# Chunked linear attention with MoE: half of the head pairs crossed between partition halves, keys scaled by ACT out of PSUM

### Which function is being tuned?

```python
q, k, v = silu(causal_conv(xn @ W.T))          # each (4, 1024, 16, 64)
k = k / norm(k)
alpha, beta = sigmoid(xn @ Wa.T + ba), sigmoid(xn @ Wb.T + bb)
def step(S, (kt, vt, qt, at, bt)):             # S: 64x64 for each batch and head
    upd = vt - at * (S @ kt)
    S = clip(at * S + bt * outer(upd, kt), -5, 5)
    return S, S @ qt
out = x + (y * silu(xn @ Wg.T + bg)) @ Wo.T + moe(xn)
```

### What does the change do?

For the upper four head pairs, the two heads trade halves of the partitions in q, k and v (by the order in which weights, taps and gates are loaded). Products that lead from these to values, scores and states go across (`crossed`): rows of one half into output partitions of the other. The loops of the crossed groups take pairs in the order 0, 4, 1, 5, ... (`FOURS`), lower and upper pairs writing different PSUM banks. Four results now lie as halves of two banks each (`region`, `cell`): values and keys with y in banks 1 and 2, z and the state sum in banks 3 and 4. The gates go to banks 6 and 7. Waits are added where two groups now share banks. Keys are turned one slot later, after `cum`; ACT copies them in 8 activations with a scale each, and the multiply on POOL (`end_keys`) goes. On DVE the key peaks move behind the residual. The cut diff leaves out loads and semaphore counts.

```diff
+        C_AT, Y_AT, Z_AT, S_AT = (1, 0), (1, 256), (3, 0), (3, 256)
+        region = lambda at: PS[:, at[0]:at[0] + 2, at[1]:at[1] + 256]
+        cell = lambda at, half, hp: ps[at[0] + hp // 4][head[half], at[1] + hp % 4 * CK:at[1] + hp % 4 * CK + CK]
+        crossed = lambda hp, h: 1 - h if hp >= HP // 2 else h
+        FOURS = [hp for m in range(HP // 2) for hp in (m, m + HP // 2)]
...
             def keys_queries(f):
...
-                for hp in range(HP):
+                if f - LATE >= 1:
+                    pe.wait_ge(gate_ready, 4 * ((f - LATE - 2) // B + 1))
+                for hp in FOURS:
...
-            def turn_keys(f, z):
-                if ok(z + 1):
-                    pe.wait_ge(nvc_ready, z + 2)
+            def turn_keys(f, c):
+                if ok(c):
+                    pe.wait_ge(yc_ready, c + 1)
+                if f - LAG + 1 >= 0:
+                    pe.wait_ge(nvc_ready, f - LAG + 2)
...
             def turn_values(z, f):
...
-                    pe.wait_ge(kt_copied, done)
+                    pe.wait_ge(kd_ready, done)
                     pe.wait_ge(km_ready, done)
...
             def chain_z0(c):
...
                 if c >= 2:
                     pe.wait_ge(w_ready, c - 1)
+                    pe.wait_ge(s_ready, c - 1)
-                for hp in range(HP):
+                for hp in FOURS:
...
+            def chain_y_state(c):
+                pe.wait_ge(kgqg_ready, c + 1)
+                if c >= 1:
+                    pe.wait_ge(yc_ready, c)
+                pe.wait_ge(nvc_ready, min(c + 3, NCH))
+                for hp in FOURS:
+                    for h in range(2):
+                        last = mm(cell(Y_AT, crossed(hp, h), hp), st[head[h], bat(c), hp, :], qg[head[h], c % RING, hp, :],
+                                  start=(hp % 4 == 0), stop=False, skip_group_check=True)
+                last.then_inc(ys_ps, 1)
...
                 if ok(f + 1):
                     cum(f + 1)
+                if ok(f - 1):
+                    turn_keys(f - 1, c - 1)
                 if ok(c):
                     double1(c)
...
                 if ok(c):
+                    chain_y_state(c)
                     chain_s(c)
-                    chain_y(c)
-                if ok(f):
-                    turn_keys(f, z)
-
+                    chain_y_new(c)
...
-                fn(gb[:, f % 2, :, :], by_hp(E_BANK), ACT.Exp).then_inc(gb_ready, 1)
+                fn(gb[:, f % 2, 0:HP // 2, :], by_hp(E_BANK)[:, 0:HP // 2, :], ACT.Exp)
+                for h in range(2):
+                    last = fn(gb[head[h], f % 2, HP // 2:HP, :], by_hp(E_BANK)[head[1 - h], HP // 2:HP, :], ACT.Exp)
+                last.then_inc(gb_ready, 1)
...
             def copy_keys(f):
                 act.wait_ge(kt_ps, f + 1)
...
-                fn(kd[:, f % RING_KD, :, :], by_hp(C_BANK), ACT.Copy).then_inc(kt_copied, 1)
+                act.wait_ge(gam_ready, f + 1)
+                for hp in range(HP):
+                    last = fn(kd[:, f % RING_KD, hp, :], ps[C_AT[0] + hp // 4][:, hp % 4 * CK:(hp % 4 + 1) * CK], ACT.Copy,
+                              scale=gam[:, f % 2, hp, CK - 1:CK])
+                last.then_inc(kd_ready, 1)
...
                 if ok(f + 1):
                     decays(f + 1)
+                if ok(f - 1):
+                    copy_keys(f - 1)
                 if ok(c):
                     halves1(c)
...
             def key_peaks(f):
-                dve.wait_ge(kt_copied, f + 1)
-                d.tensor_reduce(col3(kmax, f), by_hp(C_BANK), AX.X, ALU.max, apply_absolute_value=True).then_inc(km_ready, 1)
+                dve.wait_ge(kd_ready, f + 1)
+                d.tensor_reduce(col3(kmax, f).rearrange("p (a h) -> p a h", a=2), region(C_AT).rearrange("p a (h t) -> p a h t", t=CK), AX.X, ALU.max, apply_absolute_value=True).then_inc(km_ready, 1)
...
                 if ok(c - 1):
                     new_state(c - 1)
+                if ok(z):
+                    residual(z)
                 if ok(f - 1):
                     key_peaks(f - 1)
-                if ok(z):
-                    residual(z)
```

More of the change, by code:

```diff
@@ L86, in front @@
         k_sq = sb("k_sq", [P, 2, T])
-        pair = sb("pair", [P, 2])
+        pair = sb("pair", [P, 3])
         norm2 = sb("norm2", [P, 2 * 256])
@@ L171, in _ @@
             for a, name in enumerate("qkv"):
-                sp.dma_start(big["w_qkv"][:, a, :], dram["W%sT" % name]).then_inc(sems["w_in"][a], 16)
+                w_to, w_from = [ap.rearrange("p (h g c) -> p h g c", g=2, c=CK) for ap in (big["w_qkv"][:, a, :], dram["W%sT" % name])]
+                sp.dma_start(w_to[:, 0:HP // 2, :, :], w_from[:, 0:HP // 2, :, :]).then_inc(sems["w_in"][a], 16)
+                for g in range(2):
+                    sp.dma_start(w_to[:, HP // 2:HP, g, :], w_from[:, HP // 2:HP, 1 - g, :]).then_inc(sems["w_in"][a], 16)
             sp.wait_ge(zeroed, 1)
@@ L183, in _ @@
                 for a, name in enumerate("qkv"):
-                    sp.dma_start(big["taps"][:, :, a, :], dram["conv_%s_w" % name].rearrange("(h p) o k -> p h (o k)", p=P)).then_inc(sems["taps_in"], 16)
-                    sp.dma_start(big["conv_bias"][:, :, a], dram["conv_%s_b" % name].rearrange("(h p) -> p h", p=P)).then_inc(sems["taps_in"], 16)
+                    t_from = dram["conv_%s_w" % name].rearrange("(h p) o k -> p h (o k)", p=P)
+                    b_from = dram["conv_%s_b" % name].rearrange("(h p) -> p h", p=P)
+                    sp.dma_start(big["taps"][:, 0:HP // 2, a, :], t_from[:, 0:HP // 2, :]).then_inc(sems["taps_in"], 16)
+                    sp.dma_start(big["conv_bias"][:, 0:HP // 2, a], b_from[:, 0:HP // 2]).then_inc(sems["taps_in"], 16)
+                    for g in range(2):
+                        sp.dma_start(big["taps"][head[g], HP // 2:HP, a, :], t_from[head[1 - g], HP // 2:HP, :]).then_inc(sems["taps_in"], 16)
+                        sp.dma_start(big["conv_bias"][head[g], HP // 2:HP, a], b_from[head[1 - g], HP // 2:HP]).then_inc(sems["taps_in"], 16)
             sp.dma_start(big["wg"][:], dram["WgT"]).then_inc(sems["wgo_in"], 16)
@@ L195, in _ @@
                             rows = dram["ab"][i * H:(i + 1) * H, :].rearrange("(h g) t -> g h t", g=2)[h2]
-                            sp.dma_start(rows, ab[32 * h2 + 8 * i:32 * h2 + 8 * i + HP, :]).then_inc(ab_out, 16)
+                            at = 32 * h2 + 8 * i
+                            sp.dma_start(rows[0:HP // 2, :], ab[at:at + HP // 2, :]).then_inc(ab_out, 16)
+                            others = dram["ab"][i * H:(i + 1) * H, :].rearrange("(h g) t -> g h t", g=2)[1 - h2]
+                            sp.dma_start(others[HP // 2:HP, :], ab[at + HP // 2:at + HP, :]).then_inc(ab_out, 16)
                 hp, a, b = step(u)
@@ L206, in _ @@
             sp.wait_ge(res_out, 16 * NG)
-            sp.wait_ge(ab_out, 16 * 4)
+            sp.wait_ge(ab_out, 16 * 8)
         @block.gpsimd
@@ L321, in norms @@
                 if j == 0:
-                    pe.wait_ge(pads, 3)
+                    pe.wait_ge(pads, 4)
                     pe.wait_ge(counted, 1)
@@ L328, in norms @@
                     col = 2 * (hp % 4 * B * 8 + b * 8 + c)
-                    last = mm(norm_cols[:, col:col + 2], k_sq[:, j % 2, c * P:(c + 1) * P], pair[:], start=True, stop=True)
+                    last = mm(norm_cols[:, col:col + 2], k_sq[:, j % 2, c * P:(c + 1) * P], pair[:, hp // 4:hp // 4 + 2], start=True, stop=True)
                 last.then_inc(norm_ps, 1)
@@ L369, in _ @@
                 if hp == 0 and b == 0:
-                    pe.wait_ge(w_in[a], 16)
+                    pe.wait_ge(w_in[a], 48)
                 if u == 2:
@@ L417, in _ @@
             nc.scalar.activation(prob[:], prob[:], ACT.Exp).then_inc(prob_ready, 1)
-            act.wait_ge(taps_in, 6 * 16)
+            act.wait_ge(taps_in, 18 * 16)
             act.wait_ge(b1_ps, 1)
@@ L457, in hidden_rows @@
                 if k == 0 and e == 0:
-                    act.wait_ge(ab_out, 16 * 4)
+                    act.wait_ge(ab_out, 16 * 8)
                 if k == 0 and e >= 2:
@@ L501, in _ @@
             d.memset(pair[CK:P, 1:2], 1.0).then_inc(pads, 1)
+            d.memset(pair[0:CK, 2:3], 1.0).then_inc(pads, 1)
             chain = Tally(dve_chain)
@@ L613, in _ @@
             nc.vector.tensor_tensor(dx[:], raws, softplus[:], ALU.subtract).then_inc(clamped, 1)
-            dve.wait_ge(taps_in, 6 * 16)
+            dve.wait_ge(taps_in, 18 * 16)
             dve.wait_ge(moe_w_in, 64)
@@ L765, in stream @@
              "o_ps o_ready").split()]
-        kt_copied = sem("kt_copied")
+        ys_ps = sem("ys_ps")
         tail, tail_ps, tail_in = sem("tail"), sem("tail_ps"), sem("tail_in")
@@ L777, in stream @@
         kq_pair = PS[:, 6:8, :].rearrange("p a (h i t) -> p (a h) i t", h=HP // 2, i=2)
-        E_BANK, C_BANK, Z_BANK, S_BANK, Y_BANK, D_BANK = 0, 1, 2, 3, 4, 5
+        E_BANK, D_BANK = 0, 5
```

(78 more changed lines are left out.)

7 lines of the change are left out of this document (3 added, 4 removed).

### Where does the old version spend its time?

How to read it: one execution, slowest core, us unless ns; L and a number is a source line. 1 busy time by engine, 2 the same in 40 slices (tenths; PEclk the granted TensorE clock), 3 DMA queues, 4 the chain that set the end, 5 groups by cost and what they waited for, 6 DMA issues and landing times.

```text
span 1492.6 us, 58127 instructions
## 1 busy us (share of the span) xinstructions
PE 1227.9 (82%) x25554; PEld 1030.9 (69%) x25618; DVE 1189.4 (80%) x1829; ACT 866.4 (58%) x1751; POOL 630.3 (42%) x632
## 2 busy tenths in 40 slices
PE   5775999898855467999899999899899899898781
PEld 3332566565523457889889889889889889888771
DVE  5898989888999389778778778778778778778715
ACT  3465767686755445565565665665665665664430
POOL 3475000000375444545545545555455455554320
PEclk9698999999996678999999999999999999999985
DMA  9353333442568523223233233233233233231100
GB/s 296 72 199 127 144 130 138 148 152 108 186 164 156 123 61 64 64 58 72 56 66 73 51 71 72 50 72 73 49 72 70 53 63 66 64 63 40 29 8 4
DMA packets 250785, 135.39 MB, mean 91 GB/s; under 512 B 213875, under 2 KB 231546, under 8 KB 250496
## 3 DMA queue, kind: packets, MB, share of 16 engines
q1 hardware_dynamic: 244576, 119.65, 30.1%
q0 software_dynamic: 5952, 11.97, 4.3%
HBM read 68.78 MB, written 64.49 MB: 89 GB/s over the span
## 4 chain that ended last, share of the span: by engine, by line
PE 48%; ACT 9%; DVE 5%; issue 4%; another core or an unknown queue 0%; DMA 0%; POOL 0%; POOLq 0%; SPq 0%; ACTq 0%; DVEq 0%
PE PS L861 7%; PE PS L947 5%; PE PS L985 4%; PE PS L961 4%; PE PS L958 4%; PE PS L924 4%; PE PS L846 4%; PE PS L873 4%; ACT gam L1051 3%; PE PS L900 3%; PE PS L908 3%; PE PS L934 2%; PE PS L887 2%; PE PS L974 2%; ACT gate L1117 2%
## 5 line engine op out<-in xcount | busy, mean ns | idle before, releaser
L624 DVE SCALAR_TENSOR_TENSOR conv<-PS,taps,conv 128x1023 f32<-128x1023 f32 (+2 forms) x288 | 363.3, 1280 | 38.6 <-ACT conv L428 31.6
L377 PE MATMUL PS<-xT,w_qkv 128*128 128x512 f32 x384 | 207.2, 668 | 63.4 <-DVE conv L624 50.7
L377 PEld LDWEIGHTS PS<-xT,w_qkv 128*128 128x128 f32 x384 | 74.5, 210 | 151.9 <-DVE conv L624 75.6
L1176 POOL TENSOR_TENSOR nv<-nv,k_norm 128x512 f32<-128x512 f32 x64 | 66.8, 1044 | 231.8 <-ACT nv L1058 231.8
L428 ACT ACTIVATE conv<-PS,taps 128x1024 f32<-128x1024 f32 x96 | 106.5, 1109 | 76.4 <-PE PS L377 75.2
L1225 DVE TENSOR_REDUCE rows_x<-prod 128x2 f32<-128x2 f32 (+18 forms) x304 | 130.9, 430 | 10.4
L1165 POOL TENSOR_TENSOR kg<-kq,gb 128x512 f32<-128x512 f32 x64 | 83.0, 1296 | 131.1 <-PE PS L961 125.0
L1107 ACT ACTIVATE yc<-PS 128x512 f32<-128x512 f32 x64 | 38.2, 597 | 164.1 <-PE PS L961 164.1
L861 PE MATMUL PS<-kq 64*64 64x128 f32 x2048 | 130.8, 279 | 2.0 <-DVE pT L1283 1.9
L438 ACT ACTIVATE act_out<-conv,conv_bias 128x1024 f32<-128x1024 f32 x96 | 110.1, 1146 | 33.8 <-DVE conv L624 30.2
L958 PE MATMUL PS<-qg,st 64*64 64x64 f32 x2048 | 124.6, 220 | 0.0
(11 more groups left out here) (219 smaller groups left out, 3003.1 us busy)
## 6 DMA issues: line engine op xcount, KB each, us to landing
qkv_scratch<-act_out SPq DMA_DIRECT2D x96, 512.0 KB, 2.7
kq<-qkv_scratch SPq DMA_DIRECT2D x128, 256.0 KB, 4.0
v_in<-qkv_scratch SPq DMA_DIRECT2D x64, 256.0 KB, 5.3
moe_in<-zero SPq DMA_DIRECT2D x8, 320.0 KB, 6.3
rows_in<-moe_in POOLq DMA_DIRECT2D x8, 320.0 KB, 4.3
moe_out<-rows_out POOLq DMA_DIRECT2D x8, 320.0 KB, 3.1
res<-in_x SPq DMA_DIRECT2D x8, 256.0 KB, 5.8
w<-in_w SPq DMA_DIRECT2D x1, 2048.0 KB, 11.7
```

Of the source, the lines that this page charges most:

```text
L377: last = mm(ps[2 * (u % 3) + half][:], w[:, a, hp * P:(hp + 1) * P], xT[:, b * T + half * 512:b * T + (half + 1) * 512], start=True, stop= ...
L624: d.scalar_tensor_tensor(out=out, in0=pair_of(u)[:, 0:T - s], scalar=taps[:, hp, a, TAPS - 1 - s:TAPS - s], in1=out, op0=ALU.mult, op1=ALU ...
```

### What were the times without the change?

| what | value |
|---|---|
| median of 3 runs | 1501.01 us (1497.31 to 1501.59) |
| profiled execution: own time, span | 1494.27 us, 1492.6 us |
| mean granted TensorE clock | 0.936 |
| PE matmul busy | 1227.9 us (82%) |
| PE weight load busy | 1030.9 us (69%) |
| DVE busy | 1189.4 us (80%) |
| ACT busy | 866.4 us (58%) |
| POOL busy | 630.3 us (42%) |
| chain that ended last | PE 48%, ACT 9%, DVE 5%, issue 4% |

### Did it help?

New time over old: 1.081, so slower.

The changed kernel takes 1620.28 us (median of 4 runs, 1613.46 to 1624.46) against 1499.16 us before: a ratio of 1.081, 95% interval 1.0759 to 1.086, so 8% slower. The profiled execution has a span of 1618.3 us and a mean granted clock of 0.859 (before 1492.6 us and 0.936).

A forecast was written before the change was run, and what follows sets the result against it. A loop through DVE was to bound the slot: 4.2 to 4.3 us idle plus 11.07 of work, 15.3 us, 1.7 above before; 58 slots give 97 us more, the front a few at most: 1595 us, between 1525 and 1640.

The forecast's parts named there:

- the logs: cumulative logs on TensorE, following z in the loop from state update to key peaks: put at 1.10 us.
- TensorE's saving: six groups of a slot may run four tiles at once: near 2.8 us a slot off, unable to shorten the loop.
- loop through DVE: state update, z, logs, exponentials, eight copies, key peaks: some 5.0 us, 4.2 to 4.3 idle; with DVE's work 15.3 us.
- the growth of a full slot: each slot that has all the parts becomes 1.7 us longer, as the loop exceeds the slot of before.
- slot of before: slot in the stream of the kernel before, 22 state updates in 300 us: 13.64 us.
- DVE's work: DVE's busy time in a slot, taken from the kernel before into the loop: 11.07 us.
- count of 58 full slots: about 58 slots have all the parts; at 1.7 us each, 97 us more.
- the gates' slot: has slack on DVE, but ACT's longer list there holds TensorE up about as long as the loop does elsewhere.

### Why was the prediction right in its mechanism, and what was mis-sized?

The forecast was 1595 us, 1525 to 1640; measured were 1620.28.

**The main cause** is that the change makes z (the product of keys and state that the residual needs) wait for the state update of the same slot, with the cumulative logs of the decays, their exponentials and the eight key copies behind z in program order. All that the slot needs next hangs on it. Moving z behind the logs and the turned (transposed) keys in TensorE's list, with no work and no wait taken away, brought the kernel from 1620.28 to 1527.25 us: 93 of the 121 us.

**TensorE's saving was seen and is worth nothing here.** The forecast had it that TensorE sheds work, about 2.8 us a slot, that no longer sets the pace. It does shed work: the 32 weight loads of z took 0.59 us in place of 1.02, those of keys and queries 0.86 in place of 1.72 (timelines before, then after).

```profile
968.72 1.02 PEld L924 LDWEIGHTS PS<-st,kg 64*64 64x64 f32 x32
971.36 1.72 PEld L861 LDWEIGHTS PS<-kq 64*64 64x64 f32 x32
```

```profile
1000.42 0.59 PEld L947 LDWEIGHTS PS<-st,kg 64*64 64x64 f32 x32 [1.09 <-DVE st L1321]
1003.08 0.86 PEld L881 LDWEIGHTS PS<-kq 64*64 64x64 f32 x32
```

At full clock these crossed groups run about twice as fast. With other groups slowed by the low clock, a slot's busy time on TensorE fell by 1.4 us, half of the forecast (12.94 to 11.54, over twelve whole groups of four slots); over the whole kernel it fell by 80 us, and the time rose.

**The loop through DVE was named rightly.** The forecast counted 5.0 us from the end of the state update to the key peaks and 4.2 to 4.3 us of it idle. The chain has 4.77 us with TensorE's clock high and 5.31 us with it low, and the mean of 48 slots is 5.02. DVE's waits for z and for the copies are (18.9 + 65.5) us in 300, 4.4 us a slot.

**Mis-sized: the growth of a full slot, put at 1.7 us, came out as 2.1.** Two terms of the sum were off. The slot of before was taken as 13.64 us, 300 us divided by the 22 state updates in them, but 300 us are no whole number of groups of four slots; over twelve whole groups (from the ninth state update to the fifty-seventh) it was 14.07. The loop was put at 15.3 us, 4.2 to 4.3 of idleness and 11.07 of work; over twelve whole groups the slot was 16.18 after the change. DVE's waits for z and for the copies are 4.34 us of that and its work 10.97, both as forecast; what was taken as nothing without a reason is its idleness in the rest of the slot, 0.87 us. A slot of before that is 0.4 too short and a loop that is 0.9 too short partly cancel, so that the forecast came within 25 us of the time is in part luck. The count of 58 full slots was sound: 56 slots grew by 2.08 us each, 116 us in all, and the last seven by 3 together.

Within the loop the logs were put at 1.10 us, their price at full clock. They took 26.6 / 19 = 1.40, because TensorE now idles up to 4 us before z and its granted clock then falls to 0.50. DVE's work was taken as fixed; it went from 11.32 to 10.97 us, nearly all of it in the products of two tensors (3.22 to 2.91), beside which POOL now has one multiply less.

**Wrong: that the gates' slot, every fourth, in which TensorE also does the output gates, lengthens about as much.** In the group of four read from the traces it went from 17.71 to 17.75 us; the slot ahead of it went from 11.81 to 16.32, the one behind it from 13.12 to 14.37, and the fourth from 13.6 to 16.6. The even 1.7 us for every slot is a mean that no kind of slot has.

**Not seen: a second loop.** The forecast has one loop, closed by the key peaks. With the peaks taken from older keys, so that DVE waits for nothing there, the kernel still took 1600.73 us, because the eight copies also stand ahead of ACT's halves, its copies for the triangular inversion, for which TensorE's chain to the value update (w) and the outputs (y) waits. In the slot read from that run TensorE went through this chain at the low clock, which cost 1.6 us in two of its groups alone, so how much of the second loop is order and how much is clock stays open. Moving z, at the head of both loops, gained more than cutting this one.

**Not by itself the cause: the scaled copies.** Put alone into the kernel before, at the end of ACT's slot, they made no difference (1499.5 us). Undone in the changed kernel, with POOL multiplying again, they gave nothing either (1621.76 us): DVE's wait for the copies fell by 1.05 us a slot, and its work grew by 1.3 us in the products that run beside POOL's multiply. With that multiply left out, and with it the decay of the keys, the kernel took 1576.77 us: shorter copies are worth 44 us where nothing takes them back, and 78 us over the kernel before remain.

**Open:** the 28 us that remain with z moved. In that run the copies still precede ACT's halves, the mean clock was 0.87, and TensorE paused inside groups; which of these holds it was not tried. Open too is what the low clock costs: with spare matmuls ahead of z the logs went back to 1.15 us, but the clock fell elsewhere, z was late in one slot of four, and the kernel took 1621.6 us.

### What carries over to other kernels?

Before a wait is added at the head of an engine's slot, follow everything behind it in program order, on all engines, until it comes back to the one that releases the wait; if it comes back in the same slot, the slot cannot be shorter than the sum of that loop, and faster work outside it does not help. A step that waits late belongs behind the steps that need nothing. Where two loops share a part, look there first: here cutting the wait in one loop alone bought 20 us, and reordering the shared part 93.

### What did the runs show of the hardware?

Four 64x64 tiles at once work: with pairs crossed and the two kinds in different banks, 32 loads of weights for 64 columns took 0.57 to 0.60 us in place of 1.02. The page "TensorEngine Tiling (Array Packing)" of the Trainium skill, under Key Properties, says that tiles load and multiply independently; the trace agrees.

DVE's products and POOL hold each other up: a product of 128x768 took 0.95 us by itself, 1.31 us where POOL's multiply had begun 0.56 us earlier, and 1.66 us beside POOL's gating; the gating took 2.00 us in place of 1.27 where such a product had begun 0.45 us before it. The Trainium skill, "SBUF — State Buffer", section "SBUF: two separate sides", has a port pair that goes to whichever begins first, a DVE instruction with two operands in SBUF or a POOL instruction that reads SBUF, for the whole instruction, while the other waits. The trace agrees in the main: POOL's multiply had 0.50 us left when the product of 1.31 us began, which would make 1.45 us; and the reductions of 128x768 between those products, with one operand, kept their 0.953 us in all these runs.

TensorE's granted clock fell to 0.50 after short idleness (2.25 us before z in the slot shown, some 0.8 us after the work had begun again; 0.98 us left it high), and with spare work put there it fell elsewhere. With the spare matmuls, and with z moved, TensorE also stopped within a group, for 1.61 us in the row shown, with no semaphore that the profile shows; what it waits for was not found.
